# Where the channel sums of y come from: returned by VectorE's column accumulations, or from ones columns and two-column matmuls on TensorE

## What was changed

Every column accumulation on VectorE (48 of an image's 96 groups) also returns the sum over the elements it writes, per channel, into a column of `ysum_part`. As the columns are added last, these are the final values of y. Per image and channel block one reduction sums the 12 partial sums, and one reduction at the end sums the images into the last column of `gram_sb`. The columns of ones, their memsets, the two-column matmul of each 128 pixels and the two-column addition in `gram_add` are gone; the wide matmul has 256 columns instead of 258, and the rows of the moments in DRAM 257 elements instead of 258.

```diff
--- before.py
+++ after.py
@@ -37,7 +37,7 @@
     GS, EPS = 16, 0.001
     GROUPS = C // GS
     BPC = P // GS
-    GC = 2 * P + 2
+    GC = 2 * P + 1
     HALF_TOP = 2.0 ** 15
     ATT_UP = 2.0 ** 14
     QP = 6
@@ -133,15 +133,15 @@
 
         vbuf = ctx.enter_context(nc.sbuf_tensor("vbuf", [P, 2 * R * 2 * P], F16))
 
-        ytr = ctx.enter_context(nc.sbuf_tensor("ytr", [P, 2, SB, GC], F16))
+        ytr = ctx.enter_context(nc.sbuf_tensor("ytr", [P, 2, SB, 2 * P], F16))
 
         vearly = ctx.enter_context(nc.sbuf_tensor("vearly", [P, R * 2 * P], F16))
-        vin_early = [ytr[:, :, :, 0:2 * P].rearrange("p u s c -> p (u s) c"), vearly[:, :].rearrange("p (r c) -> p r c", r=R)]
+        vin_early = [ytr[:, :, :, :].rearrange("p u s c -> p (u s) c"), vearly[:, :].rearrange("p (r c) -> p r c", r=R)]
 
         pbuf = sb("pbuf", [P, 2 * RT * H])
         pstage = pbuf[0:H, :].rearrange("p (v r i) -> p v r i", v=2, r=RT)
         ytr_slots = [ytr[:, 0, :, :], ytr[:, 1, :, :],
-                     pbuf[:, :].bitcast(F16)[:, 0:SB * GC].rearrange("p (s c) -> p s c", s=SB)]
+                     pbuf[:, :].bitcast(F16)[:, 0:SB * 2 * P].rearrange("p (s c) -> p s c", s=SB)]
         xmax = sb("xmax", [P, NQ])
         ones_row = sb("ones_row", [1, P])
         ident = sb("ident", [P, P])
@@ -149,6 +149,8 @@
         stat = sb("stat", [P, 10, H])
         gram_sb = sb("gram_sb", [P, KC, GC])
         cst = sb("cst", [P, 26])
+        ysum_part = sb("ysum_part", [P, KC, NG])
+        ysum = sb("ysum", [P, N, KC])
 
         vout = vbuf[:, :].rearrange("p (u k s h c) -> p u k s h c", u=2, k=KC, s=SUB, h=2)
         xt_halves = xt[:, :, :, :].bitcast(F16).rearrange("p u k t -> p u (k t)")
@@ -261,6 +263,7 @@
         y_stored = [[sem(f"y_stored{u}_{p}") for p in range(YP)] for u in range(2)]
         ytr_free = [sem(f"ytr_free{u}") for u in range(3)]
         gram_added = sem("gram_added")
+        ysum_added = sem("ysum_added")
         gram_out = sem("gram_out")
         gram_in = sem("gram_in")
         fact_made = sem("fact_made")
@@ -402,7 +405,7 @@
                     sp.wait_ge(y_stored[u][p], 32 + 16)
             for f in range(FS):
                 load_y(0, 0, f)
-            sp.wait_ge(gram_added, N * KC + 1)
+            sp.wait_ge(ysum_added, 1)
             sp.dma_start(gram_dram[:, :].rearrange("(k p) c -> p k c", p=P), gram_sb[:, :, :]).then_inc(gram_out, 16)
             sp.wait_ge(gram_out, 16)
             for k in range(KC):
@@ -711,7 +714,6 @@
 
             dve.wait_ge(consts_loaded, 8 * 16)
             nc.vector.tensor_scalar(wv_gam, wv_raw, gam, None, ALU.mult).then_inc(weights_scaled, 1)
-            nc.vector.memset(ytr[:, :, :, 2 * P:GC], 1.0)
             nc.vector.tensor_scalar(out_bias, out_bias, gam, None, ALU.mult)
             link(nc.vector.tensor_scalar(bv_rep, bv_rep, gam, None, ALU.mult))
             link(nc.vector.tensor_reduce(bv_top, bv_rep, AX.X, ALU.max, apply_absolute_value=True))
@@ -784,7 +786,11 @@
                     l = g * R
                     dst = acc4[:, cu, l:l + R, :] if o == 0 else acc4[:, cu, :, l:l + R]
                     part = agg_lines[k % 2] if o == 0 else agg_lines[k % 2].rearrange("p r y -> p y r")
-                    nc.vector.scalar_tensor_tensor(dst, part, v_down, dst, ALU.mult, ALU.add).then_inc(pair_free, 1)
+                    if o == 0:
+                        nc.vector.scalar_tensor_tensor(dst, part, v_down, dst, ALU.mult, ALU.add).then_inc(pair_free, 1)
+                    else:
+                        nc.vector.scalar_tensor_tensor(dst, part, v_down, dst, ALU.mult, ALU.add,
+                                                       accum_out=ysum_part[:, cc, g:g + 1]).then_inc(pair_free, 1)
 
                 def turned_low(i):
                     dve.wait_ge(bank_high, n * BANK_USES + (i + 1))
@@ -890,16 +896,13 @@
 
                 def gram_add(cc):
                     dve.wait_ge(ytr_free[2], n * (KC * NB // 3) + ((cc + 1) * NB // 3 + 1))
-                    nc.vector.scalar_tensor_tensor(gram_sb[:, cc, 2 * P:GC], gram_ps[:, 2 * P:GC], y_down,
-                                                   gram_sb[:, cc, 2 * P:GC], ALU.mult, ALU.add)
+                    nc.vector.tensor_reduce(ysum[:, n, cc:cc + 1], ysum_part[:, cc, :], AX.X, ALU.add)
                     nc.vector.scalar_tensor_tensor(gram_sb[:, cc, 0:2 * P], gram_ps[:, 0:2 * P], y_down2,
                                                    gram_sb[:, cc, 0:2 * P], ALU.mult, ALU.add).then_inc(gram_added, 1)
 
                 for k in range(NA):
                     for i in COL_TURNS.get(k, ()):
                         turned_low(i)
-                    if k == NG:
-                        nc.vector.memset(ytr_slots[2][:, :, 2 * P:GC], 1.0)
                     accumulate(k)
                     for block_done in TURNS.get(k - 1, ()):
                         y_low(*block_done)
@@ -909,6 +912,8 @@
                     y_low(KC - 1, b)
                 gram_add(KC - 1)
 
+            dve.wait_ge(gram_added, N * KC + 1)
+            nc.vector.tensor_reduce(gram_sb[:, :, 2 * P:GC], ysum[:, :, :].rearrange("p n k -> p k n"), AX.X, ALU.add).then_inc(ysum_added, 1)
             steps[0] = CHAIN0 + N * (SMALL + BOUNDS)
             INV = 1.0 / (N * HW)
             dve.wait_ge(gram_in, 16 * (2 * KC + 1))
@@ -1099,11 +1104,8 @@
                         pe.wait_ge(gram_added, n * KC + (cc + 1))
                     pe.wait_ge(bank_free, n * BANK_USES + (BANK_G + cc * NB + b + 3))
                     for s in range(SB):
-
-                        nc.tensor.matmul(gram_ps[:, 0:GC], ytr_slots[b % 3][:, s, 0:P], ytr_slots[b % 3][:, s, :],
-                                         start=b == 0 and s == 0, stop=False, skip_group_check=True)
-                        last = nc.tensor.matmul(gram_ps[:, 2 * P:GC], ytr_slots[b % 3][:, s, P:2 * P], ytr_slots[b % 3][:, s, 2 * P:GC],
-                                                start=False, stop=b == NB - 1 and s == SB - 1, skip_group_check=True)
+                        last = nc.tensor.matmul(gram_ps[:, 0:2 * P], ytr_slots[b % 3][:, s, 0:P], ytr_slots[b % 3][:, s, :],
+                                                start=b == 0 and s == 0, stop=b == NB - 1 and s == SB - 1, skip_group_check=True)
                     last.then_inc(ytr_free[b % 3], 1)
 
                 for k in range(NA):
```

## What the kernel has to compute

```python
q, k, v = (einsum('nchw,oc->nohw', x, w) + b for each of the three projections)
e_row = einsum('ncyx,ncyi->niyx', q, k); e_col = einsum('ncyx,ncix->niyx', q, k)   # e_col's diagonal is -1e30
attn = softmax(concatenate([e_row, e_col], axis=1), axis=1)
y = gamma * (einsum('niyx,ncyi->ncyx', a_row, v) + einsum('niyx,ncix->ncyx', a_col, v)) + x
m = mean(y, axis=(0, 2, 3))                       # needs the sum of y of each channel
T = (y - m) by groups of 16 channels
L = cholesky((1 - 0.001) * T T^t / N + 0.001 * I)
out = solve_triangular(L, I) T
```

## Where the time went without the edit

| | before |
|---|---|
| median of 3 runs | 5211.07 us (5204.84 to 5217.04) |
| profiled execution | 5213.15 us, span 5211.3 us |
| TensorE (PE) busy | 4595.0 us, 88% |
| VectorE (DVE) busy | 3166.4 us, 61% |
| ScalarE (ACT) busy | 2240.8 us, 43% |
| TensorE in the chain that ended last | 57% |
| DMA in that chain | 22% |
| DVE in that chain | 13% |

### One profiled run, no edit

How to read it: one execution, slowest core, us unless ns; L and a number is a source line. 1 busy time by engine, 2 the same in 40 slices (tenths; PEclk the granted TensorE clock), 3 DMA queues, 4 the chain that set the end, 5 groups by cost and what they waited for, 6 DMA issues and landing times.

```text
span 5211.3 us, 98161 instructions
## 1 busy us (share of the span) xinstructions
PE 4595.0 (88%) x41538; PEld 3668.0 (70%) x41538; DVE 3166.4 (61%) x3975; ACT 2240.8 (43%) x2943; POOL 1337.5 (26%) x1067
## 2 busy tenths in 40 slices
PE   8998999899989999899989998899889998677776
PEld 5777777777778677777777777777777777543333
DVE  6755784677557765577457846685557655533333
ACT  3643365336533554345433653355434543233332
POOL 1640064104520263015400551036202640000000
PEclk9998999899999999899989998999989998899999
DMA  7689858995799678976898589967897789599999
GB/s 228 199 235 295 278 172 254 293 311 164 246 252 309 203 226 245 286 249 189 242 284 290 167 261 268 301 188 237 248 273 237 221 230 295 220 428 428 428 427 407
DMA packets 862338, 1395.94 MB, mean 268 GB/s; under 512 B 42544, under 2 KB 731216, under 8 KB 830160
## 3 DMA queue, kind: packets, MB, share of 16 engines
q1 hardware_dynamic: 647536, 898.83, 57.9%
q10 hardware_dynamic: 214368, 490.83, 25.6%
HBM read 898.21 MB, written 453.55 MB: 259 GB/s over the span
## 4 chain that ended last, share of the span: by engine, by line
PE 57%; DMA 22%; DVE 13%; ACT 3%; issue 2%; POOL 2%; SPq 1%; ACTq 0%; DVEq 0%
PE pair L993 23%; DMA att<-y_dram 10%; PE bank L1024 10%; PE pair L1083 8%; DMA xs<-v_dram 3%; PE misc L1103 3%; DMA vbuf<-v_dram 3%; DVE qk L787 3%; PE bank L1093 3%; PE misc L1048 2%; DMA qk<-x 2%; PE bank L1134 2%; PE pair L1134 2%; PE bank L1009 1%; DMA y_dram<-qk 1%
## 5 line engine op out<-in xcount | busy, mean ns | idle before, releaser
L454 POOL TENSOR_TENSOR xs<-xt,xs 128x512 fp32r<-128x512 f32 x576 | 859.1, 1493 | 2795.7 <-ACT xs L518 2794.8
L993 PE MATMUL pair<-wv_hi,xs 128*128 128x512 f32 x4608 | 1499.2, 397 | 54.2 <-POOL xs L454 39.1
L993 PEld LDWEIGHTS pair<-wv_hi,xs 128*128 128x128 f32 x4608 | 868.5, 188 | 266.2 <-POOL xs L454 38.3
L787 DVE SCALAR_TENSOR_TENSOR qk<-pair,cst,qk 128x768 f32<-128x768 f32 x624 | 633.4, 1016 | 441.8 <-PE pair L1083 441.2
L993 PE MATMUL pair<-wv_lo,xs 128*128 128x512 f32 x2304 | 901.1, 391 | 0.0
L518 ACT CAST xs<-xt 128x512 fp32r<-128x512 f32 x576 | 377.0, 656 | 881.2 <-PE pair L993 860.4
L730 DVE SCALAR_TENSOR_TENSOR vbuf<-pair,cst,vbuf 128x512 f16<-128x512 f32 x576 | 404.3, 743 | 280.6 <-ACT vbuf L525 280.5
L659 ACT ACTIVATE ytr<-bank,cst 128x512 f16<-128x512 f32 x384 | 261.4, 686 | 597.6 <-PE misc L1105 382.6
L954 DVE TENSOR_SCALAR att<-pair,cst 128x384 f32<-128x384 f32 x384 | 237.1, 618 | 458.4 <-PE pair L1134 458.4
L1024 PE MATMUL bank<-att,wqk 128*128 128x384 f32 x1536 | 500.4, 487 | 0.0
L993 PEld LDWEIGHTS pair<-wv_lo,xs 128*128 128x128 f32 x2304 | 435.1, 189 | 82.8
(11 more groups left out here) (145 smaller groups left out, 7010.8 us busy)
## 6 DMA issues: line engine op xcount, KB each, us to landing
att<-x SPq DMA_DIRECT2D x192, 768.0 KB, 5.8
xt<-x SPq DMA_DIRECT2D x288, 512.0 KB, 4.4
v_dram<-vbuf ACTq DMA_DIRECT2D x288, 512.0 KB, 4.7
qk<-x SPq DMA_DIRECT2D x192, 768.0 KB, 8.8
y_dram<-qk ACTq DMA_DIRECT2D x192, 768.0 KB, 8.6
out<-att ACTq DMA_DIRECT2D x128, 1152.0 KB, 18.7
att<-y_dram SPq DMA_DIRECT2D x120, 1152.0 KB, 18.0
xt<-v_dram SPq DMA_DIRECT2D x208, 384.0 KB, 9.5
```

The costliest lines, as they stand in the source:

```text
L454: pool.tensor_tensor(xs[:, q, 1, :, :], xt[:, t % 2, :, q::SUB], xs[:, q, 0, :, :].bitcast(F32), ALU.subtract).then_inc(xs_lo, 1)
L787: nc.vector.scalar_tensor_tensor(dst, part, v_down, dst, ALU.mult, ALU.add).then_inc(pair_free, 1)
L993: last = nc.tensor.matmul(pair[:, t % 2, q, :], lhs, rhs, start=i == 0, stop=i == len(terms) - 1)
```

## Timing with the edit

The kernel now needs 0.51% less time.

The changed kernel took 5184.76 us (median of 5 runs, 5175.01 to 5189.88) against 5211.07 us before: 0.9949 of it, 95% interval 0.9932 to 0.9967, so about 26 us (17 to 35 us by the interval) or 0.5% faster. The mean granted clock of TensorE was 0.960 in the profiled execution before and 0.958 in the one after, so the clock is not what changed.

A forecast was written before the change was run, and what follows sets the result against it. TensorE was taken to bound the last channel block and mostly the third, VectorE the first, DMA the second. 5211 us less 34 us on TensorE plus 10 us on VectorE gave 5187 us, range 5160 to 5217 us.

The forecast's parts named there:

- the gain on TensorE: Products of y's channel blocks: without two-column matmuls about 4.3 us less per image, 34 us over eight images.
- The price of one small matmul: TensorE's queue: a two-column matmul holds its place for 0.03 us, not its record's 0.17 us; 69 us if all counted.
- The last channel block: Its products: steps of 1.02 us, TensorE never waiting, next image's projections also TensorE-bound; gain 2.2 us per image.
- The third channel block: Its products: steps of 2.03 us, TensorE never waiting; gain 1.5 to 2.2 us per image, since it may run into DMA.
- The second channel block: Its products lie in a stretch where TensorE waits for DMA; gain perhaps 0.5 us per image.
- The first channel block: Its products run beside VectorE's column accumulations, which are on the chain; no gain counted.
- VectorE's price: Column accumulations: a returned sum costs 0.1 us, perhaps 12 of 48 per image on the chain; 10 us lost.
- The way to a slower end: Sums cost 0.21 us, about 24 per image count (40 us); DMA holds back third block, only 18 us gained: 5233 us.

## Afterwards

### Why the prediction was right

Forecast were 5187 us, as 34 us gained on TensorE and 10 us lost on VectorE; measured were 5184.76 us, against 5211.07 us before. The direction, the place and the gain on TensorE were right. The loss on VectorE was not: no run shows it. That the forecast came within 3 us is in part luck, since the measured gain is itself known only to 17 to 35 us, and the same sum without the loss would have said 5177 us.

**Main cause.** TensorE issued 2304 small matmuls of two columns, and each held up what followed by about 0.03 us where TensorE was what everything waited for. With them alone taken away the kernel took 5180.12 us against 5213.56 us, 33 us less (20 to 43 us by the interval), which within the noise is all that the whole change gave. Behind an image's last accumulation a block of 512 pixels went from 1.025 to 0.884 us with them alone taken away, and to 0.873 us with the whole change; over eight images this part went from 174.7 to 157.1 and to 155.4 us.

**The price of one small matmul.** It was read from the distance of two starts, 0.03 us, and not from its record of 0.17 us. The record would have given 390 us for 2304 of them. All of them at 0.03 us would be 69 us; the kernel got 26. With every one issued twice it took 25 us more.

**The last channel block, forecast 2.2 us per image.** Measured were 2.42 us, 19.3 us in all, most of the gain from a quarter of the matmuls. Of the 2.42 us, 2.20 are the small matmuls and 0.22 the narrower products and the addition that went. With the small matmuls of the last block alone taken away the kernel took 5191.56 us, 22 us less than before (14 to 30 by the interval). It counts because TensorE paces this part, and the next image's projections, in which TensorE is busy for 56 of 56 us, follow at once. That 2.20 us meet the forecast so closely hides two errors that cancel. A block got 0.14 us shorter and not 0.12, because the turns behind the products also start 0.035 us sooner. But one distance per image, between two blocks near the end that have no turn between them, got 0.14 us longer (0.705 to 0.847 us).

**The third channel block, forecast 1.5 to 2.2 us per image.** Its products run beside the aggregation of the last block. The undisturbed steps went from 2.03 to 1.92 us, and to 2.13 us when the small matmuls were doubled, so TensorE paces them. But the term was too high. The part measured 10.8 us less, 1.35 us per image, and that is the most favourable pair of executions: three profiled executions with the small matmuls there once gave 384.0, 383.8 and 376.9 us, and two without them 373.2 and 374.8 us, which is 2 to 11 us or 0.3 to 1.35 us per image. Only about 93 of 136 steps have the undisturbed length; in the others other waits can take the saving back.

**The second channel block, forecast 0.5 us per image.** Not settled. The part measured 9.9 us less, but the same part came out at 579.4 us in a run where only the sums were added, against 594.3 us before: the waits for loads there change by more than the effect. The steps do show that TensorE sets part of the pace here too: 58 of 136 took 2.02 to 2.03 us before, 52 took 1.91 to 1.92 us after, and 61 took 2.12 to 2.13 us with the small matmuls doubled. By an estimate from these counts, 52 x 0.11 us is at most 6 us over the kernel, 0.7 us per image, if no later load took it back. For the second and third block together the times say 11 us, the difference of the runs without all the small matmuls and without those of the last block (5180.12 and 5191.56 us); the forecast had 16 to 22 us for them.

**The first channel block, forecast nothing.** Right: the step runs over VectorE's accumulation and low part, 3.45 us before, 3.45 us with the small matmuls doubled.

**VectorE's price, forecast 10 us: this step failed.** The prediction priced a returned sum at 0.1 us, half of a two-element operation, and let 12 per image count. The read of the accumulator is 0.082 us in its record, but the next operation starts together with it, so that only 0.01 us is added to the distance of two operations. Even if all 384 counted, that would be an estimated 4 us. With the sums alone added the kernel took 5207.43 us against 5213.56 us, ratio 0.9994 (0.9980 to 1.0007), at most 4 us more. The error was the one avoided on TensorE: a duration was taken for a slot.

**Where the rest went.** The gain by parts is 40 us, the span's is 26. The remaining parts of the profiled execution were 13.7 us longer. Most of it, 8 us, lies in the first 18 groups of the images, which took 256.8 us before and 264.8 us after; but they took 264.2 us too in the kernel before with the last block's small matmuls alone taken away, which changes nothing in these groups. The write of `gram_sb` landed after 9.1 instead of 6.9 us, but it landed anywhere from 5.4 to 9.2 us in the runs where its size had not changed. No run shows that this is a cost of the change. The kernel without the small matmuls, which has none of VectorE's new work, gained 33 us (20 to 43 us), and this interval holds the 26 us.

**The way to a slower end, 5233 us,** wanted a sum at 0.21 us and DMA that holds back the third block's steps. The first does not hold (0.01 us). Nor does the second: the undisturbed steps there follow TensorE, 2.03 us before, 1.92 us after and 2.13 us with the small matmuls doubled.

### What to carry to other kernels

Price a small instruction by the distance of the starts around it. Here its record overstated it several times on both engines that were looked at (0.17 us for 0.03 on TensorE, 0.08 us for 0.01 on VectorE). Then count it only in the steps that its engine paces: here the last channel block, which stands alone and gave most of the gain, about 93 of 136 steps of the third, and under half of those of the second. A sum over elements that VectorE already writes came from that very instruction nearly free (0.01 us each).

### What the runs showed of the hardware

- A `scalar_tensor_tensor` that returns a sum is two instructions. The second, 0.082 us, starts about 0.94 us after the first, whose record is 1.02 us long, together with the next operation: the sum adds 0.01 us to the distance.
- A small matmul with weights of its own costs what surrounds it too: taking four per block away, and nothing else, gave 0.14 us in a row of turns and products (0.105 us between the products' starts, 0.035 us in the four turns behind them) and 0.10 us beside the aggregation. Four more behind the first ones cost 0.10 us in either place.
- A load-bound stretch moves by itself: the aggregation of channel block 2 summed to 579.4 and 594.3 us in two executions with the same work on TensorE and the same loads.
